# Router steps of a two-layer gated attention kernel, moved by one unit within the attention stage

### What is the reference?

```python
x = x + tanh(g_xattn[1]) * L1_xattn(layernorm(x), ctx, ctx, mask, wq, bq, wk, bk, wv, bv, wo, bo)  # 16 heads of 8, 77 keys
...
# second expert network, on layernorm(x)
logits = x @ W_gate_router            # 128 x 8
scores = sigmoid(logits)
_, sel = top_k(scores + expert_bias, 2)
```

### What was edited?

TensorE's router product goes from unit 3 to unit 4, its turning back from unit 5 to unit 6, VectorE's copy of the logits from unit 6 to unit 7. ScalarE's copy goes from the end of unit 4 to the head of unit 5, ahead of that unit's exponential.

```diff
@@ TensorE, step(a, m, t, u), for i in range(NQ) @@
-                    if u and i == 3:
+                    if u and i == 4:
                         lg1.pe_product(pe, u)
-                    if u and i == 5:
+                    if u and i == 6:
                         lg1.pe_transpose(pe, u)
@@ ScalarE, step(a, m, t, u) @@
                 for i in range(NQ):
+                    if u and i == 5:
+                        lg1.act_copy(a_, u)
                     if m and i % 2 == 1:
                         exp(m, i // 2)
...
-                    if u and i == 4:
-                        lg1.act_copy(a_, u)
@@ VectorE, step(a, m, t, u) @@
-                    if u and i == 6:
+                    if u and i == 7:
                         lg1.dve_copy(v, u)
```

### What did one profiled run look like?

The page is one execution under the profiler, slowest core; times in us unless marked ns, Lnnn a source line. Parts: engine busy times, 40 slices in busy tenths (PEclk is TensorE's granted clock), DMA queues, the critical chain, the costliest instruction groups (busy, mean ns, idle before and its releaser), DMA issues.

```text
span 742.5 us, 12635 instructions
## 1 busy us (share of the span) xinstructions
PE 641.1 (86%) x4078; PEld 499.9 (67%) x4078; DVE 557.7 (75%) x1275; ACT 426.2 (57%) x665; POOL 103.9 (14%) x131
## 2 busy tenths in 40 slices
PE   5676574899999999998599999989997399999996
PEld 3565453687787787776377766767665277888884
DVE  3766656698898898888478787677776678888885
ACT  4233221477777777776277767667665145555553
POOL 3444321020000000000400122022022100000000
PEclk9667765799999999999699999999999689999998
DMA  5313100000000000001244233412400000000000
GB/s 164 104 55 108 33 9 0 1 0 1 1 0 0 0 0 0 0 29 44 69 107 124 73 78 98 124 42 81 114 1 1 1 0 1 15 15 27 14 15 28
DMA packets 23704, 29.33 MB, mean 39 GB/s; under 512 B 3313, under 2 KB 17522, under 8 KB 23666
## 3 DMA queue, kind: packets, MB, share of 16 engines
q1 hardware_dynamic: 23666, 28.84, 13.8%
HBM read 19.99 MB, written 8.85 MB: 39 GB/s over the span
## 4 chain that ended last, share of the span: by engine, by line
PE 67%; DVE 19%; issue 5%; ACT 5%; POOL 2%; DMA 1%; DVEq 1%; SPq 0%; ACTq 0%; POOLq 0%
PE psum L397 12%; PE psum L398 12%; PE psum L399 12%; PE psum L1247 6%; PE psum L1262 3%; PE psum L1237 2%; DVE c_mx L1418 2%; PE psum L386 2%; DVE xn L326 2%; PE psum L914 2%; DVE c_sm L1424 2%; PE psum L1238 2%; PE psum L1568 2%; DVE stats L294 2%; DVE xl L358 1%
## 5 line engine op out<-in xcount | busy, mean ns | idle before, releaser
L397 PE MATMUL psum<-xh,w_hi 128*128 (+1 forms) x248 | 103.2, 416 | 2.5 <-DVE d_hr L1656 2.1
L1359 ACT ACTIVATE c_pt<-psum 77x512 f32<-77x512 f32 x128 | 74.9, 586 | 52.7 <-PE psum L1247 52.7
L398 PE MATMUL psum<-xl,w_hi 128*128 (+1 forms) x248 | 99.9, 403 | 0.0
L399 PE MATMUL psum<-xh,w_lo 128*128 (+1 forms) x248 | 99.5, 401 | 0.0
L980 ACT ACTIVATE b_hr<-psum,b1s 128x512 f32<-128x512 f32 x128 | 80.8, 685 | 15.6 <-PE psum L399 15.5
L864 DVE TENSOR_TENSOR b_hl<-b_hs,b_hh 128x1024 fp32r<-128x1024 f32 x64 | 78.1, 1221 | 15.4 <-ACT b_hh L858 15.4
L1040 DVE TENSOR_TENSOR b_hs<-b_hr,psum 128x1024 f32<-128x1024 f32 x64 | 77.7, 1214 | 15.5 <-ACT b_hr L980 14.0
L858 ACT ACTIVATE b_hh<-b_hs 128x1024 fp32r<-128x1024 f32 x64 | 67.9, 1061 | 33.2 <-PE psum L399 33.1
L1247 PE MATMUL psum<-ident,c_pf 128*77 128x128 f32 x512 | 73.5, 282 | 0.1
L1418 DVE TENSOR_REDUCE c_mx<-psum 128x8 f32<-128x616 f32 x64 | 50.9, 795 | 22.7 <-PE psum L1238 22.6
L1247 PEld LDWEIGHTS psum<-ident,c_pf 128*77 128x77 f32 x512 | 57.8, 150 | 13.6 <-issue 10.6
(11 more groups left out here) (209 smaller groups left out, 1247.4 us busy)
## 6 DMA issues: line engine op xcount, KB each, us to landing
w_hi<-c_q_spread SPq DMA_DIRECT2D x24, 256.0 KB
stage<-in_weights SPq DMA_DIRECT2D x8, 576.0 KB, 4.2
c_q_spread<-w_hi SPq DMA_DIRECT2D x7, 512.0 KB, 3.3
ctxg<-in_ctxT SPq DMA_DIRECT2D x16, 156.0 KB, 4.3
c_k_spread<-w_lo SPq DMA_DIRECT2D x8, 312.0 KB, 2.2
x_all<-in_x SPq DMA_DIRECT2D x8, 256.0 KB, 2.8
out_dram<-x_all SPq DMA_DIRECT2D x8, 256.0 KB, 2.3
c_kb<-c_k_spread SPq DMA_DIRECT2D x48, 39.0 KB
```

The costliest lines, as they stand in the source:

```text
L397: pe.matmul(o, wh, h, start=start, stop=False)
L398: pe.matmul(o, wh, l, start=False, stop=False)
L399: return pe.matmul(o, wl, h, start=False, stop=stop)
L1359: a_.activation(pt[:, q % NC4, :], bank[2 + q % 2][0:S2, :], ACT.Copy).then_inc(pt_done, 1)
```

### What were the times without the change?

| what | value |
|---|---|
| time, median of three runs | 745.79 us |
| the profiled execution | 744.32 us |
| its span in the profile | 742.5 us |
| TensorE busy, whole span | 641.1 us (86%) |
| VectorE busy, whole span | 557.7 us (75%) |
| ScalarE busy, whole span | 426.2 us (57%) |
| TensorE busy in 440 to 465 us (stage c) | 22.80 of 25.00 us, clock 1.00 |
| VectorE busy there | 18.79 us |
| ScalarE busy there | 17.05 us |

### What did the forecast say?

TensorE was taken to set the attention stage's pace almost everywhere, so only its waits could be gained: 3.8 us plus about 0.7 us, 4.5 us, giving 741.3 us, range 738.5 to 745.0.

### What happened to the run time?

New time over old: 0.9887, so faster.

| | time, median | runs |
|---|---|---|
| kernel before | 745.95 us | 743.23 to 747.07 |
| changed kernel | 737.33 us | 736.93 to 738.88 |
| ratio | 0.9887 | 95% interval 0.9861 to 0.9913 |

The medians lie 8.6 us apart. The profiled execution of the changed kernel took 737.57 us, its span is 735.8 us, against 742.5 us.

A forecast was written before the change was run, and what follows sets the result against it.

The forecast's parts named there:

- the wait before the turning back: Attention stage, TensorE waiting for ScalarE's logits copy: moving the transposes one unit later removes 3.8 us in six passes.
- scores that start sooner: TensorE after the router product: the next scores start earlier, at most some 0.2 us a pass, about 0.7 us in all.
- worth little by itself: TensorE's router product one unit later: its operand is ready, unit 4's transposes start about 0.4 us sooner.
- VectorE's earlier maximum in unit 6: VectorE, unit 6: ScalarE's logits and query copies run about a microsecond sooner, so the next maximum is not held.
- The way to the other side: ScalarE, unit 5: the copy waits, delaying exponential and transposes, 0.7 us in six passes, 750 us; slower by over 0.5% 0.09.

### Why was the prediction wrong?

The forecast was 741.3 us, between 738.5 and 745.0 us, by a gain of 4.5 us; the measured median is 737.33 us against 745.95 us. The direction and the place were right: the attention stage gains, in the six passes with a router step beside full heads, by waits of TensorE, and nothing in the emptier last steps (from the last maximum of the scores to the last copy of logits 27.3 us before, 563.95 to 591.28, and 27.3 us after, 557.90 to 585.17). "The stage" below runs from the first to the last maximum, and a pass is one of those six steps.

**The main cause.** In each pass of the kernel before, TensorE stood behind the scores of unit 5 until ScalarE had copied the router's product; that copy came late because in ScalarE's queue it stood behind a copy of probabilities, and TensorE ran the transposes for that one only after the router product, which in turn waited for VectorE. Moving the product behind those transposes takes 1.40 us off the start of the logits copy. The product's move alone gave 738.47 us against 745.32 us, and 6.6 us in the stage, as much as the whole change in its six passes. Moving only ScalarE's copy to the head of its unit, with everything else in its old place, removed the same wait and gave 5.0 us in the stage (741.95 against 745.25 us over all). The Trainium skill, page "Perfetto Trace Analysis", section "Tensor Engine Instruction (MATMUL, LD_WEIGHTS)", calls ScalarE's queue strictly first in, first out. The traces agree: in the kernel before, the product was through at 443.73 us (its last part started at 443.33 us and took 0.40 us), and its copy began only at 445.98 us, right behind the two copies ahead of it.

**The step that failed: the size of the two terms.** The prediction added two terms: 3.8 us for the wait before the turning back, over six passes (0.73 us in five, 0.16 us in the sixth, in which no new queries are made), and about 0.7 us for scores that start sooner. The turning back moved alone, which removes the wait and leaves the scores' start, gained 5.1 us in the stage; the whole change gained 6.6 us in its six passes, which leaves 1.5 us for the scores.
- The wait was worth 0.95 us in a full pass, as the turning back alone and ScalarE's copy alone both show (0.38 us in the sixth). The profile calls the idle time 0.73 us because it counts from the modelled end of the last scores product (445.47 plus 0.42 us). But in the changed kernel the next matrix product starts 0.26 us after the start of that one (444.59 to 444.85), and in the kernel before it was 1.15 us (445.47 to 446.62): 0.89 us. The four transposes took 0.50 us of the queue after the wait (446.62 to 447.12) and take 0.44 us without it (447.10 to 447.54); together 0.95 us. The same page and section of the Trainium skill says that the end of a TensorE instruction in the profile is an estimate. This pass fits that: without the wait, the next product starts 0.16 us before that end (0.26 against 0.42 us behind the start).
- The earlier scores are worth 0.31 us in that pass, not "at most some 0.2 us". In the kernel before, the scores of unit 5 started 0.36 us after the subtraction that they need (445.15 against 444.79 us), now 0.05 us after it (444.26 against 444.21 us).

With 5.1 and 1.5 us for the two terms the sum would have been 6.6 us and the forecast 739.2 us (745.79 less 6.6), inside the range, though still 1.9 us above the measured median.

**The rest of the 8.6 us did not come again.** The six passes gain 6.6 us in the traces. The same program, with ScalarE's copy written at the old line and therefore in the same queue order, took 739.36 us against 745.32 us, 6.0 us, and lies inside the predicted range; the two 95% intervals, 0.9861 to 0.9913 and 0.9887 to 0.9941, both hold 6.6 us. All eight executions of this queue order have a median of 738.6 us, all 26 of the unchanged kernel 745.3 us, 6.8 us apart; those of the unchanged kernel alone lie between 743.07 and 747.28 us. What makes up each single difference stays open. One part that differs between executions is seen, the later rise of the clock at the start of the stage (0.70 against 0.94 of full speed for 4 us), where the profiled execution of the changed kernel lost 1.0 us.

**What was credited to the wrong line.** The prediction called the product's move "worth little by itself" and had the wait go because the turning back stands one unit later. That later place alone does remove it (741.63 us against 745.32 us, 5.1 us in the stage), but beside the product's move it adds nothing in the stage: 6.6 us with it and without it. The product's move alone gave 6.9 us over all. The prediction let the transposes of unit 4 start about 0.4 us sooner, by the wait alone; they started 1.40 us sooner, mostly because the product itself, 0.88 us of TensorE's queue (442.77 to 443.65 us), now stands behind them too. It saw that ScalarE's copy would run about a microsecond sooner, but did not draw from it that this already takes away TensorE's wait for that copy. It also expected VectorE's earlier maximum in unit 6 to matter; with the turning back alone that maximum stays where it was and the pass still gains 0.95 us.

**The way to the other side did not come about.** It was that the copy "at the head of ScalarE's unit 5" would wait for the later product and hold back the exponential behind it. The copy stood directly ahead of that exponential before, too: the end of unit 4 is the head of unit 5, so this part of the change moves no instruction, which the neighbouring unit's first line shows. Nor did the copy wait for the product: it started 1.40 us sooner, at 444.00 us, with no idle time of ScalarE before it.

### What carries over to other kernels?

When an engine waits for another one's copy, look at what stands ahead of that copy in its queue, and who feeds it: here the cause lay upstream of the copy, and any one of three moves removed the wait, so their gains must not be added (in the stage 6.6, 5.1 and 5.0 us alone, 6.6 us for the product and the turning back together). Price a wait of TensorE by the distance from start to start, with and without the wait, not by the idle time beside it: here 0.95 us against 0.73 us. Compare an edit's old and new place in the engine's queue before giving it a cost; a line moved from the end of one unit to the head of the next may move nothing.

### What was not expected of the hardware?

In one execution TensorE's clock rose from half to full speed later at the start of the stage than in another, with the same instructions in that step: 0.70 against 0.94 of full speed in the 4 us after the first 8 us at 0.50, and the step ended 1.0 us later. A difference of about a microsecond between two single traces can thus come from a stretch that the change does not touch; compared pass by pass behind that stretch, the product alone and the whole change differ by a few hundredths of a microsecond.
